# A graph layer and a product-key feed-forward layer: all sixteen tiles written out, norms cut in two heads, adjacency in four transfers

**Trace summary.** The page is one execution under the profiler, slowest core; times in us unless marked ns, Lnnn a source line. Parts: engine busy times, 40 slices in busy tenths (PEclk is TensorE's granted clock), DMA queues, the critical chain, the costliest instruction groups (busy, mean ns, idle before and its releaser), DMA issues.

```text
span 2727.5 us, 39073 instructions
## 1 busy us (share of the span) xinstructions
PE 1864.5 (68%) x8974; PEld 1411.4 (52%) x9094; DVE 2232.9 (82%) x8408; ACT 1252.5 (46%) x2708; POOL 2018.0 (74%) x2056
## 2 busy tenths in 40 slices
PE   7677777778788888878745556455555666576666
PEld 5455555555566666657524344334344454454544
DVE  5888888878889888898878788787887888888884
ACT  5455555655556565565542333233332433333333
POOL 2777777777777777777777777777777777777774
PEclk8667776777778787887777777777777788788787
DMA  3333333333333333333333333333333333333332
GB/s 91 110 119 116 117 117 100 118 116 117 119 114 104 117 117 117 119 101 104 102 105 105 104 106 105 102 106 104 106 104 106 104 105 106 104 104 105 105 103 65
DMA packets 105740, 292.42 MB, mean 107 GB/s; under 512 B 33488, under 2 KB 37200, under 8 KB 103376
## 3 DMA queue, kind: packets, MB, share of 16 engines
q0 software_dynamic: 98304, 268.57, 33.8%
q1 hardware_dynamic: 6960, 21.59, 2.3%
q10 hardware_dynamic: 288, 0.28, 0.0%
HBM read 289.25 MB, written 1.05 MB: 106 GB/s over the span
## 4 chain that ended last, share of the span: by engine, by line
POOL 34%; issue 25%; DMA 13%; PE 12%; DVE 12%; ACT 3%; POOLq 1%; DVEq 0%; ACTq 0%; PEldq 0%
POOL rows L362 34%; DMA rows<-kv,idx 13%; DVE acc L1136 7%; PE p_c L811 4%; PE p_x L773 2%; PE p_o L848 2%; PE p_s L837 1%; PE p_s L804 1%; PE p_c L741 1%; ACT k_t L452 1%; DVE best L1169 1%; ACT L469 0%; PE p_s L805 0%; DVE idx L1231 0%; DVE v L1088 0%
## 5 line engine op out<-in xcount | busy, mean ns | idle before, releaser
L362 POOL DMA_INDIRECT rows<-kv,idx x2048 | 1997.7, 975 | 656.8 <-issue 613.1
L1136 DVE SCALAR_TENSOR_TENSOR acc<-rows,wgt,acc 128x256 f32<-128x256 f32 x1920 | 922.1, 480 | 331.8 <-DMA rows<-kv,idx 304.3
L773 PE MATMUL p_x<-cst,prob 128*128 128x128 f32 x1280 | 283.1, 383 | 374.9 <-DVE x L1281 188.7
L848 PE MATMUL p_o<-pt,v 128*128 128x128 f32 x2560 | 463.9, 347 | 33.6 <-ACT pt L446 33.6
L446 ACT ACTIVATE pt<-p_x 128x512 f32<-128x512 f32 x560 | 323.7, 597 | 321.7 <-PE p_x L773 316.7
L848 PEld LDWEIGHTS p_o<-pt,v 128*128 128x128 f32 x2560 | 425.5, 255 | 69.9 <-ACT pt L446 69.9
L773 PEld LDWEIGHTS p_x<-cst,prob 128*128 128x128 f32 x1280 | 226.0, 202 | 394.3 <-issue 197.0
L837 PE MATMUL p_s<-k_t,q_t 128*128 128x512 f32 x640 | 339.3, 663 | 29.5 <-PE p_o L848 18.1
L811 PEld LDWEIGHTS p_c<-k_t,pt 128*128 128x128 f32 x1920 | 316.7, 251 | 50.7 <-ACT pt L446 42.8
L811 PE MATMUL p_c<-k_t,pt 128*128 128x32 f32 x1920 | 315.3, 322 | 23.5 <-ACT pt L446 23.5
L485 ACT ACTIVATE prob<-p_s,neg_max 128x1024 f32<-128x1024 f32 (+1 forms) x224 | 193.2, 869 | 109.7 <-DVE neg_max L1264 109.3
(11 more groups left out here) (176 smaller groups left out, 2483.1 us busy)
## 6 DMA issues: line engine op xcount, KB each, us to landing
rows<-kv,idx POOLq DMA_INDIRECT x2048, 2.8
v<-adj SPq DMA_DIRECT2D x16, 1024.0 KB, 5.1
out<-x SPq DMA_DIRECT2D x16, 64.0 KB
x<-x SPq DMA_DIRECT2D x2, 384.0 KB, 4.8
rows<-wqpk SPq DMA_DIRECT2D x1, 512.0 KB, 9.9
rows<-keys SPq DMA_DIRECT2D x1, 512.0 KB, 11.6
wq_s<-wq SPq DMA_DIRECT2D x1, 512.0 KB, 11.6
wo_s<-wo SPq DMA_DIRECT2D x1, 512.0 KB, 12.8
```

The lines of the kernel that those rows point to most:

```text
L362: nc.gpsimd.indirect_dma_start(out=rows[:, k, :], out_offset=None, in_=kv, in_offset=bass.IndirectOffsetOnAxis(ap=idx[:, h, k:k + 1], axis=0),
L773: last = nc.tensor.transpose(bank[:, i * P:(i + 1) * P], source[:, (4 * g + i) * P:(4 * g + i + 1) * P], ident)
L848: blocks(prob, 4 * chunks, lambda m, block_t: nc.tensor.matmul(p_o[:, 0:P], v[:, m, h % MH, :], block_t, start=(m == 0), stop=(m == 4 * ch ...
L1136: ins = nc.vector.scalar_tensor_tensor(to, rows[:, k, :], wgt[:, h, k:k + 1], to, ALU.mult, ALU.add)
```

**Old kernel.**

| | before |
|---|---|
| time, median of 3 runs | 2722.41 us (2721.83 to 2724.99) |
| profiled execution: time / span | 2729.35 / 2727.5 us |
| DVE busy | 2232.9 us (82%) |
| POOL busy | 2018.0 us (74%) |
| PE busy | 1864.5 us (68%) |
| ACT busy | 1252.5 us (46%) |
| gathers on POOL (L362) | 2048, 1997.7 us busy, mean 975 ns |
| adjacency transfers | 16 of 1024 KB |

**Task.**

```python
def gnn(x, adj, W, a, gamma, beta):                 # x: layernormed input
    h = (x @ W).reshape(n, 4, 32)
    e = src[:, :, None] + dst.T[None, :, :]         # h . a, both halves
    e = where(adj[:, None, :] > 0, where(e > 0, e, 0.2 * e), -9e15)
    out = einsum('nhm,mhd->nhd', softmax(e), h).reshape(n, 128)
    return (out - mean) / sqrt(var + 1e-5) * gamma + beta
def ffn(x, ...):                                    # x: layernormed again
    q = (x @ Wq) * 128 ** -0.5
    # 16 best of 128 keys on each side, then the 16 best of their 256 sums
    weights, ind = product_key_top16(x @ Wq_pk, pk_keys)
    k = einsum('bnhk,bnhkd->bnhd', softmax(weights), keys_table[ind])
    v = einsum('bnhk,bnhkd->bnhd', softmax(weights), values_table[ind])
    return causal_attention(q, k, v) @ Wo
x = x + gnn(layernorm(x), adj, ...)
x = x + ffn(layernorm(x), ...)
```

**Modification.** Every tile is written out: no loop is left on SP, ACT, PE and DVE, while POOL keeps its own. From tile 1 on, the graph norm's statistics stay at the end of a head and its second half (after ACT's root) goes into the next head behind sum 13, with the root at the start of that head on ACT; the second layer's norm goes from head 5 to heads 2 and 3, its root to the start of head 3 and its transpose to head 4. The norm's input moves to a buffer of its own, `gnorm`. Adjacency tiles from group 2 on arrive in four transfers of 512 columns, each with its own semaphore, and each sent for as soon as its quarter of the mask is made.

```diff
-SPANS = [(0, 1, 8, 1), (1, 4, 8, 1), (4, 5, 8, 1), (5, 6, 8, 1), (6, 7, 8, 1), (7, 8, 4, 1), (8, 9, 0, 1), (9, 12, 0, 1),
-         (12, 13, 0, 1), (13, 15, 0, 1), (15, 16, 0, 0)]
+SPANS = [(t, t + 1, MH if t < NT // 2 - 1 else GH if t < NT // 2 else 0, int(t < NT - 1)) for t in range(NT)]
...
+            def load_part(g, c):
+                cols = slice(c * BANK, (c + 1) * BANK)
+                sp.dma_start(adj_s[:, cols], adj_v[:, g, cols]).then_inc(adj_part[c], 16)
...
-                    for g in range(3, 5):
...
-                        sp.wait_ge(adj_free, 2 * t + g)
-                        sp.dma_start(adj_s, adj_v[:, 2 * t + g, :]).then_inc(adj_in, 16)
+                for c in range(QUADS):
+                    if pieces == MH:
+                        sp.wait_ge(mask_made, 2 * QUADS * t + c + 1)
+                        load_part(2 * t + 3, c)
...
+                if pieces == MH and first < 6:
+                    for c in range(QUADS):
+                        sp.wait_ge(mask_made, 2 * QUADS * t + QUADS + c + 1)
+                        load_part(2 * t + 4, c)
... ACT
-                    norm_now = (h == 0 and ended) or (h == GH and pieces)
+                    if first:
+                        norm_now = ended and h == 1 or nxt and h == 3 or pieces and h == GH + 1
+                    else:
+                        norm_now = h in (GH, GH + 1)
+                    if first and norm_now:
+                        sqrt_step()
...
-                    if norm_now:
+                    if first == 0 and h == GH:
                         sqrt_step()
... PE
-                    if h == 5 and nxt:
+                    if h == (4 if first else 5) and nxt:
                         xn2_transpose(t + 1)
... DVE
             def mask_quarter(g, par, c):
-                if c == 0:
-                    dve.wait_ge(adj_in, g * 16 + 16)
-                last = mark(nc.vector.tensor_scalar(mask[par][:, cols], adj_s[:, cols], 0.0, MASKED, ALU.is_le, ALU.mult))
-                if c == 3:
-                    dve.wait_ge(dve_step, last)
-                    dve.sem_inc(adj_free, 1)
-                    dve.sem_inc(mask_ready, 1)
+                dve.wait_ge(adj_part[c], g * 16 - 16)
+                nc.vector.tensor_scalar(mask[par][:, cols], adj_s[:, cols], 0.0, MASKED, ALU.is_le,
+                                        ALU.mult).then_inc(mask_made, 1)
...
+                    if first:
+                        end_b = 2 * t if h == 1 and ended else 2 * t + 1 if h == GH + 1 and pieces else None
+                    else:
+                        end_b = end
...
-                    if h == 5 and nxt:
+                    if h == (2 if first else 5) and nxt:
                         norm_stats(x1[:, t + 1, :])
...
-                    if h == 5 and nxt:
+                    if h == (3 if first else 5) and nxt:
                         front_b(t + 1)
...
                     if end is not None:
                         graph_end_a(end, int(h == 0))
+                    if first and end_b is not None:
+                        graph_end_b(end_b)
...
-                    if end is not None:
-                        graph_end_b(end)
+                    if first == 0 and end_b is not None:
+                        graph_end_b(end_b)
```

More of the change, by code:

```diff
@@ L144, in build @@
         gout = sb("gout", [P, GH, GD])
+        gnorm = sb("gnorm", [P, GH, GD])
         best = sb("best", [P, 2, 2, TOPK])
@@ L239, in build @@
         adj_in = sem("adj_in")
+        adj_part = [sem(f"adj_part{c}") for c in range(QUADS)]
+        mask_made = sem("mask_made")
         ld_x = [sem(f"ld_x{c}") for c in range(len(BLOCKS))]
@@ L320, in _ @@
             sp.dma_start(wo_s[:], wo.rearrange("(h d) n -> d h n", d=D)).then_inc(ld_late, 16)
-            for g in range(1, 3):
-                sp.wait_ge(adj_free, g)
-                sp.dma_start(adj_s, adj_v[:, g, :]).then_inc(adj_in, 16)
-            def body(t, first, pieces, nxt):
[L327 to L330, removed]
-                    for g in range(3, 5):
-                        if first == 6 and g == 4:
-                            continue
-                        sp.wait_ge(adj_free, 2 * t + g)
-                        sp.dma_start(adj_s, adj_v[:, 2 * t + g, :]).then_inc(adj_in, 16)
+            def load_part(g, c):
+                cols = slice(c * BANK, (c + 1) * BANK)
+                sp.dma_start(adj_s[:, cols], adj_v[:, g, cols]).then_inc(adj_part[c], 16)
+            sp.wait_ge(adj_free, 1)
+            sp.dma_start(adj_s, adj_v[:, 1, :]).then_inc(adj_in, 16)
+            sp.wait_ge(adj_free, 2)
+            for c in range(QUADS):
+                load_part(2, c)
+            def body(t, first, pieces, nxt):
+                for c in range(QUADS):
+                    if pieces == MH:
+                        sp.wait_ge(mask_made, 2 * QUADS * t + c + 1)
+                        load_part(2 * t + 3, c)
+                    if c == 1 and first:
+                        sp.wait_ge(res_ready, t)
+                        sp.dma_start(out_v[:, t - 1, :], x1[:, t - 1, :]).then_inc(out_done, 16)
+                if pieces == MH and first < 6:
+                    for c in range(QUADS):
+                        sp.wait_ge(mask_made, 2 * QUADS * t + QUADS + c + 1)
+                        load_part(2 * t + 4, c)
             over_tiles(sp, T, body)
@@ L599, in body @@
                         graph_take(h - 1)
-                    if h == 5 and nxt:
+                    if first == 0 and h == GH + 1:
                         sqrt_step()
@@ L798, in graph_logits @@
                 if j == 0 and 0 in chunks:
-                    pe.wait_ge(mask_ready, t * 2 + (p // GH + 2))
+                    if isinstance(t, int) and t == 0 and p < GH:
+                        pe.wait_ge(mask_ready, 2)
+                    else:
+                        pe.wait_ge(mask_made, t * 2 * QUADS + p // GH * QUADS)
                     pe.wait_ge(src_ready, (t * 2 + (p // GH + 2)) * GH)
@@ L1102, in norm_apply @@
                 return nc.vector.tensor_scalar(out, source, mv[:, 0:1], std[:, 1:2], ALU.subtract, ALU.mult)
-            flat = gout[:].rearrange("p j d -> p (j d)")
+            flat = gnorm[:].rearrange("p j d -> p (j d)")
             def graph_end_a(g, par):
@@ L1109, in graph_end_a @@
                 link(nc.vector.reciprocal(grec[:], gsum[:, par, :]))
-                link(nc.vector.tensor_tensor(gout[:], gout[:], grec[:].unsqueeze(2).to_broadcast([P, GH, GD]), ALU.mult))
+                link(nc.vector.tensor_tensor(gnorm[:], gout[:], grec[:].unsqueeze(2).to_broadcast([P, GH, GD]), ALU.mult))
                 norm_stats(flat)
@@ L1323, in _ @@
             dve.wait_ge(pt_used, BUFFERS + 4 * GH)
-            nc.vector.tensor_tensor(gout[:], p_c[:, 0:P].rearrange("p (j d) -> p j d", j=GH),
+            nc.vector.tensor_tensor(gnorm[:], p_c[:, 0:P].rearrange("p (j d) -> p j d", j=GH),
                                     grec[:].unsqueeze(2).to_broadcast([P, GH, GD]), ALU.mult).then_inc(c_free, GH)
```

**After the run.** Run time stayed within half a per cent, down by 0.37%.

| | before | after |
|---|---|---|
| time, median of 11 runs each | 2721.83 us (2716.83 to 2727.11) | 2712.34 us (2708.92 to 2718.1) |
| profiled execution: span | 2727.5 us | 2710.8 us |
| POOL busy | 2018.0 us | 2006.0 us |
| DVE busy | 2232.9 us | 2233.2 us |
| gathers, mean | 975 ns | 970 ns |

The ratio is 0.9963, with a 95% interval of 0.9951 to 0.9975: 10.1 us less (6.8 to 13.3) of 2722.

A forecast was written before the change was run, and what follows sets the result against it. POOL was taken to bound the kernel from first gather to last; gains of 6 us for roots, 1 us for loop edges and 2 us for adjacency gave 2722 - 9 = 2713 us, between 2702 and 2725 us.

The forecast's parts named there:

- POOL bounds the kernel, and only some 65 us are to be had: Of 2625 us from POOL's first gather to its last, only some 65 us are not gathers at their own pace.
- The stretched gathers come from the backlog: Gathers on POOL stretched to 1.37 us in place of 0.949 come where DVE has fallen behind and works off its backlog.
- Roots 6 us: DVE's waits for ACT's root, 33.3 us in 13 waits, go away; counted as 6 us of gain.
- loop edges 1 us: DVE's stalls at the loops' edges, most of 15.6 us, go away; 1 us of gain among the graph tiles.
- adjacency 2 us: DVE's late landing, 3.31 us of waiting after a last mask quarter, is softened; counted as 2 us of gain.
- The late rows come from the 1 MB adjacency load: DVE's 3.31 us wait for a landing just after a last mask quarter comes from the 1 MB adjacency load.
- The loop edges among the later tiles cost nothing: Removing DVE's stalls at loop edges later than the graph tiles was counted as no gain.
- The other side: Roots heading ACT's queue and eight adjacency pieces a tile delay scores and rows: 2737 us; chance of slower 0.07.

**Why the time came out as forecast, and which steps did not.**

A tile is taken in eight heads of sixteen gathers each. A gather's own pace is here the median gather of a trace and the 0.305 us to the next one.

**The main cause.** The change takes away two stalls of DVE that came one behind the other: the edge of the tile loop (about 3.1 us without a releaser) and, 23 us later, the graph norm's wait for ACT's root (4.55 to 6.02 us in tiles 2 and 3). The gathers on POOL bound the kernel, and DVE's slack, its waits for rows, did not cover both. In three traces of the kernel with both in place (as it was, once more, and with only a buffer of its own for the norm), POOL waited 1.58 to 3.81 us for indices at head 2 of tile 2 and of tile 3, right behind the two stalls. After the change there is no such wait anywhere. Heads 0 to 2 of these two tiles took 129.5, 130.1 and 130.3 us with both stalls and 122.9 us after: about 7 us in place, where the whole kernel took 10.1 us less (ratio 0.9963, 0.9951 to 0.9975). The reverse holds too: with the root made 3 us longer the kernel took 1.12% more (30.6 us), and POOL's wait behind edge and root rose to 5.58 us. What the traces do not show is where the rest of the 10.1 us lies. From the first gather to the last, POOL took 58.0, 51.4 and 52.9 us more than its own pace in the three traces and 47.6 us after, so 3.9 to 10.4 us less.

**One stall alone.** An edge alone is swallowed: with the norms moved alone both edges still held DVE for some 3.2 us, and POOL had no wait behind them. A root alone mostly is: of eleven root waits of 2.7 to 4.8 us that had no edge ahead of them in those three traces, two were followed by an index wait of POOL at the next head (1.23 and 1.98 us).

**POOL bounds the kernel, and only some 65 us are to be had.** Right, but for the size: with 0.305 us between two gathers and not 0.30 it is 58 us. DVE works 2233 us before and after; what changed is when. Counting for each gather how many slots already sent for DVE had not begun to add, the backlog stood at three or more for 559 to 594 of the 2048 gathers in the three traces with both stalls, and for 303 after.

**The stretched gathers come from the backlog.** This step failed in part. Stretch beyond the median gather was 54.1 and 47.1 us in two traces of the kernel before and 48.3 us after, though the backlog halved: after the change, gathers at a backlog under three still took 970 ns in the mean against a median of 946. Most of the 48 us is there without any stall. In sum over the span the stalls cost POOL waits (4.1 to 6.4 us beyond 0.32 us each before, none after); only locally, behind edge and root, did stretch fall too. Half of the stretch goes by what DVE runs beside the gather: the roughly 300 gathers that overlap with the two 128x864 uint16 products into `hot` or with the conversion of `v` to bf16 hold 26.4 and 25.4 us of it in the two traces before and 24.6 us after, and the 81, 81 and 104 of them that overlap by more than 0.5 us took 1.15, 1.15 and 1.13 us in the mean. The Trainium skill's page "SBUF — State Buffer", section "Who interferes with whom", lets VectorE and GpSimd contend for a shared port; gathers of up to 1.74 us fit that, but no run here isolates it.

**Roots 6 us, loop edges 1 us, adjacency 2 us.** The sum, 9 us, came out near the 10.1 us measured, but by luck: two of its terms were too small, and that the terms could be added was wrong as well. Each part was run alone in the kernel before: the tiles written out gave 0.21% (5.7 us; 2.7 to 8.7), the norms in two heads 0.31% (8.4 us; 5.2 to 11.7), the adjacency in four transfers 0.20% (5.4 us; 2.5 to 8.4). So the edges' 1 us and the adjacency's 2 us lie below what was measured, and the roots' 6 us within it; that term stood on 33.3 us of root waits in one trace, which were 18.6 us in another of the same kernel. The three add to 19.5 us, nearly twice the whole; only with all three at the low ends of their intervals (10.4 us) would they add up to it. The forecast priced each stall by itself, but they share one slack, and this shows in heads 0 to 2 of tiles 2 and 3. With the loops gone alone these took 123.2 us, as the root's wait behind the edge nearly went too (none in tile 2, 1.1 us in tile 3); with the norms moved alone 127.5 us; with the adjacency alone in four transfers 127.2 us. Against 130.0 us in the mean of the three traces with both stalls that is 6.8, 2.5 and 2.8 us, 12 us together, where the whole change gains 7. This is about half of the overlap; where the other half lies, and the rest of what norms and adjacency gave, stays open.

**The late rows come from the 1 MB adjacency load.** Borne out: in the trace of before nine of DVE's waits for a row in tiles 0 to 6 took 3.2 to 3.4 us; with the adjacency alone in four transfers none anywhere was over 2.4 us, and after the whole change one of 3.1 us is left.

**The loop edges among the later tiles cost nothing.** Borne out within the noise: gathers of tiles 8 to 15 stood 8.4 us over their own pace with the tiles written out alone, and 9.0 to 10.9 in three traces with loops.

**The other side.** The forecast's way to a slower kernel was that roots at the head of ACT's queue delay the scores. They do: DVE's waits for scores rose from 13.5 to 21.3 us, and to 30.7 us with the norms moved alone. But after the change POOL has no wait behind them; with the norms moved alone it has one of 1.58 us, right behind the 3.5 us wait for scores in tile 6.

**A trap in the traces.** A gather took 949 ns at the median in the trace of before and 946 ns in that of after, 6 us over the span. A second execution of the unchanged kernel had 946 ns, so this is no gain of the change; and an edit that moved a buffer but no stall gave 0.9995 (0.9985 to 1.0005).

**What to carry to other kernels.**

Behind an engine that bounds the kernel, price stalls by place and not by their sum: find the waits of the bounding engine itself, and look at which stalls of its supplier came within the slack before. Two small stalls close together can cost more than each by itself, and curing one can cure the other, so the gains of single cures must not be added. Before a few microseconds between two traces are put down to a change, take one more trace of the unchanged kernel.

**What the runs showed of the hardware.**

- The pace of a gather on POOL differs between executions of one program: 949 and 946 ns at the median, with 0.305 us between two in both. Over 2047 gathers this is 6 us.
- Gathers that overlapped by more than 0.5 us with a 128x864 uint16 product or a conversion of float32 to bf16 on DVE took 1.13 to 1.15 us in the mean, against a median of 0.946 to 0.949 us of all. That DVE's instruction is the cause was not isolated.
- The prologue differs between executions too: the first gather of the unchanged kernel began at 73.3 and at 78.7 us.
- A change of function table on ACT took 1.28 us of loading and 0.01 to 0.02 us around it, with no drain behind it in the rows shown: six rows from 435.69 to 440.28 us hold three loads and three small instructions. The Trainium skill's page "ScalarE: Activation LUTs", section "What ACT_TABLE_LOAD costs", states about 1283 ns, with which the rows agree, and about 1380 ns of drain besides, with which they do not; the measurement decides here.
- Where a loop of some 480 to 550 instructions on DVE went back to its start (five times in the kernel), DVE sat idle for 2.9 to 3.3 us with no releaser; written out, never.
